# Transposing the row maxima with 128 columns of weights, in a new order of steps

## The diff under test

`maxT` now reads 128 columns of weights instead of 48. `mp` becomes a view of a tile that is two blocks longer, so the 128 columns that begin at a block's first one stay within the tile; the columns past the block's 48 give rows 48 to 127 of the output, which nobody reads. The two extra blocks are zeroed once by GpSimd. All ticks of `TIMES` are new; `FILL` and `FILL_SCORES` are as they were.

```diff
@@ TIMES: every row is new; six rows of 157
-    "load_x": [0, 8, 40, 28, 88, 312, 280, 284, 716, 1296, 1316, 1964, 1928, 2464, 3132, 4272],
+    "load_x": [0, 8, 16, 68, 112, 120, 448, 452, 724, 984, 1140, 1540, 2448, 3088, 3080, 4236],
-    "load_wd": [16],
+    "load_wd": [268],
-    "load_wgu": [48],
+    "load_wgu": [20],
-    "minusm": [84],
+    "minusm": [232],
-    "pickm": [104],
+    "pickm": [288],
-    "maxT": [396, 640, 968, 1108, 1448, 1880, 2340, 2780, 3296, 3720, 4200, 4700, 5160, 5696, 6076, 6576],
+    "maxT": [388, 636, 988, 1136, 1460, 1880, 2324, 2736, 3168, 3696, 4208, 4712, 5156, 5732, 6072, 6596],
@@
-        mp = ring(2, "mp", [P, TT, 2, 3, X], BF16)
+        mp_wide = ring(2, "mp", [P, TT + 2, 2, 3, X], BF16)
+        mp = [tile[:, 0:TT] for tile in mp_wide]
@@
+        mp_zeroed = sem("mp_zeroed")
@@
                     if b == 0:
                         pe.wait_ge(identb_done, 1)
+                        pe.wait_ge(mp_zeroed, 2)
                     pe.wait_ge(mp3_done, b + 1)
                     turn(a_empty)
                     for c in range(TT):
-                        mm = pe.matmul(bank_a[0:3 * H, c * P:(c + 1) * P], mp[b % 2][:, c].rearrange("p u a x -> p (u a x)"),
+                        mm = pe.matmul(bank_a[:, c * P:(c + 1) * P], mp_wide[b % 2][:].rearrange("p t u a x -> p (t u a x)")[:, 3 * H * c:3 * H * c + P],
                                        ident_bf[:], start=True, stop=True)
@@
             nc.gpsimd.iota(iota_i[:], pattern=[[1, E]], base=0, channel_multiplier=0).then_inc(iota_i_done, 1)
+            for r in range(2):
+                nc.gpsimd.memset(mp_wide[r][:, TT:], 0.0).then_inc(mp_zeroed, 1)
             pool.wait_ge(halves_done, 2)
```

More of the change, by code:

```diff
@@ L36 @@
 TIMES = {
-    "load_x": [0, 8, 40, 28, 88, 312, 280, 284, 716, 1296, 1316, 1964, 1928, 2464, 3132, 4272],
-    "xT": [4, 136, 252, 324, 480, 744, 1016, 1404, 1780, 2388, 2904, 3328, 3748, 4244, 4824, 5188],
+    "load_x": [0, 8, 16, 68, 112, 120, 448, 452, 724, 984, 1140, 1540, 2448, 3088, 3080, 4236],
+    "xT": [4, 124, 256, 324, 468, 752, 1024, 1400, 1804, 2372, 2844, 3228, 3864, 4288, 4828, 5268],
     "lay0a": [12],
-    "load_wd": [16],
-    "lay1": [20],
-    "stats1": [24, 52, 140, 148, 196, 416, 424, 532, 876, 1704, 1844, 2200, 2240, 3196, 3456, 4536],
@@ L43 @@
-    "aggr1": [32, 60, 156, 164, 236, 420, 540, 676, 1220, 1792, 1912, 2280, 2772, 3240, 3652, 4548],
+    "load_wgu": [20],
+    "lay1": [24],
+    "stats1": [28, 52, 128, 172, 184, 240, 496, 504, 868, 1508, 1520, 2144, 2648, 3276, 4076, 4568],
+    "aggr1": [32, 56, 136, 180, 216, 280, 644, 680, 892, 1544, 1996, 2672, 2764, 3808, 4424, 4976],
     "lay0b": [36],
-    "rstd1": [44, 72, 168, 180, 244, 456, 636, 916, 1632, 1872, 2128, 2436, 2928, 3400, 3940, 4656],
-    "load_wgu": [48],
-    "wqk": [56],
@@ L48 @@
[L48 to L51, removed]
-    "minusm": [84],
-    "load_wout": [92],
-    "sel1": [96],
-    "part1": [100, 176, 300, 400, 560, 848, 1056, 1592, 2072, 2532, 3092, 3532, 3912, 4400, 5004, 5424],
@@ L73 @@
-    "s1_1": [264, 460, 652, 920, 1120, 1468, 1896, 2328, 2812, 3152, 3684, 4176, 4684, 5216, 5668, 6092],
-    "qh_copy": [268],
[3 rows of a table removed]
[L78 to L81, removed]
[8 rows of a table removed]
-    "load_bias": [384],
@@ L91 @@
-    "max_7": [392, 604, 828, 1064, 1380, 1776, 2220, 2716, 3052, 3576, 4076, 4572, 5092, 5576, 6008, 6400],
-    "maxT": [396, 640, 968, 1108, 1448, 1880, 2340, 2780, 3296, 3720, 4200, 4700, 5160, 5696, 6076, 6576],
-    "msplit": [412, 616, 940, 1088, 1416, 1808, 2244, 2732, 3136, 3672, 4104, 4596, 5116, 5596, 6040, 6496],
-    "max_copy": [428, 648, 988, 1124, 1488, 1932, 2352, 2792, 3308, 3728, 4224, 4720, 5168, 5708, 6124, 6624],
-    "max_stack": [440, 660, 996, 1140, 1596, 2004, 2408, 2804, 3364, 3836, 4304, 4836, 5180, 5724, 6140, 6652],
[20 rows of a table removed]
@@ L116 @@
-    "pv_copy": [756, 948, 1348, 1700, 2156, 2608, 3044, 3588, 4008, 4512, 4920, 5376, 5824, 6256, 6628, 7132],
-    "osel": [772, None, None, None, None, None, None, None, None, None, None, None, None, None, None, 7168],
-    "recip": [784, 1116, 1548, 1976, 2376, 2836, 3232, 3788, 4240, 4748, 5212, 5624, 6088, 6512, 6804, 7236],
-    "norml": [804, None, None, None, None, None, None, None, None, None, None, None, None, None, None, 7260],
-    "proj": [812, 1396, 1732, 2192, 2612, 3140, 3492, 4036, 4500, 5000, 5440, 5868, 6300, 6708, 6988, 7268],
@@ L121 @@
-    "proj_copy": [820, 1408, 1756, 2212, 2628, 3156, 3508, 4052, 4524, 5020, 5456, 5884, 6312, 6728, 7008, 7292],
[6 rows of a table removed]
-    "pv_spill": [None, 960, 1372, 1724, 2180, 2684, 3064, 3600, 4040, 4532, 4936, 5396, 5844, 6272, 6644, None],
[3 rows of a table removed]
-    "den_load": [None, 1036, 1444, 1868, 2288, 2748, 3148, 3664, 4148, 4604, 5012, 5472, 5912, 6344, 6692, None],
-    "x3T": [1060, 1660, 2168, 2604, 3024, 3572, 4024, 4464, 4916, 5384, 5820, 6252, 6684, 6956, 7244, 7432],
-    "x3T_copy": [1068, 1688, 2196, 2616, 3032, 3584, 4064, 4472, 4932, 5412, 5836, 6268, 6688, 6972, 7248, 7448],
@@ L135 @@
-    "router": [1080, 1720, 2228, 2644, 3056, 3632, 4080, 4488, 4948, 5448, 5852, 6288, 6700, 6984, 7264, 7476],
-    "lg": [1112, 1736, 2252, 2660, 3076, 3648, 4116, 4508, 4956, 5460, 5876, 6304, 6712, 6992, 7272, 7496],
-    "rden_spill": [None, 1132, 1560, 1988, 2396, 2848, 3244, 3808, 4256, 4764, 5228, 5640, 6108, 6524, 6816, None],
-    "gu0": [1148, 1748, 2276, 2680, 3124, 3660, 4144, 4520, 4980, 5488, 5900, 6396, 6720, 7000, 7280, 7464],
-    "rwz": [1152],
[5 rows of a table removed]
-    "g_recip": [1216, 1856, 2484, 3036, 3180, 3812, 4452, 4724, 5140, 5544, 5976, 6364, 6824, 7032, 7300, 7532],
@@ L146 @@
-    "top": [1228, 1828, 2544, 2744, 3144, 3888, 4296, 4600, 5124, 5548, 5980, 6380, 6752, 7004, 7284, 7548],
-    "weights": [1232, 1924, 2536, 3048, 3192, 3916, 4496, 4760, 5328, 5652, 5988, 6388, 6840, 7036, 7312, 7544],
-    "tanh1": [1236, 1892, 2320, 2832, 3284, 3764, 4216, 4664, 5132, 5592, 6012, 6444, 6776, 7048, 7336, 7512],
-    "wT": [1252, 1948, 2648, 3096, 3408, 3932, 4528, 4856, 5360, 5692, 6004, 6416, 6856, 7056, 7332, None],
-    "w_spill": [1260, 1972, 2664, 3108, 3416, 4044, 4564, 4944, 5368, 5784, 6196, 6424, 6868, 7072, 7344, None],
@@ L151 @@
-    "rden_load": [None, 1268, 1636, 2056, 2480, 2932, 3348, 3872, 4348, 4884, 5300, 5752, 6168, 6588, 6888, None],
-    "pv_load": [None, 1280, 1564, 1940, 2452, 2944, 3340, 3824, 4284, 4652, 5320, 5492, 6120, 6456, 6704, None],
[4 rows of a table removed]
-    "norm": [None, 1368, 1708, 2164, 2580, 3084, 3440, 3976, 4448, 4964, 5408, 5828, 6260, 6672, 6952, None],
-    "gu2": [1376, 1916, 2404, 2852, 3280, 3760, 4252, 4660, 5136, 5588, 6000, 6504, 6800, 7128, 7324, 7504],
-    "w_load": [1388, 2188, 2776, 3172, 3604, 4152, 4616, 5032, 5496, 5928, 6292, 6536, 6932, 7116, 7384, None],
[15 rows of a table removed]
@@ L175 @@
-    "down": [1788, 2720, 3176, 3580, 4084, 4576, 5040, 5500, 5908, 6328, 6648, 6924, 7212, 7388, 7612, 7656],
-    "down_copy": [1840, 2796, 3228, 3668, 4128, 4628, 5088, 5560, 5960, 6376, 6696, 6960, 7256, 7564, None, None],
[5 rows of a table removed]
-    "store": [3432, 4264, 4544, 5796, 5776, 6212, 6220, 6432, 6676, 6828, 7184, 7428, 7640, 7688, 7692, 7700],
+    "rstd1": [40, 72, 160, 204, 264, 608, 656, 696, 956, 1592, 2552, 2828, 3544, 3832, 4580, 4996],
+    "lay2": [44],
+    "wqk": [48],
+    "apply1": [60, 88, 236, 312, 416, 708, 748, 940, 1152, 2100, 2812, 3084, 3768, 4080, 4684, 5196],
@@ new lines @@
+    "wv": [64],
+    "load_wout": [76],
+    "qk": [80, 144, 292, 380, 524, 844, 1056, 1512, 2048, 2412, 2900, 3300, 3908, 4348, 4928, 5400],
+    "xT_copy": [84, 132, 272, 340, 476, 768, 1032, 1432, 1852, 2396, 2868, 3252, 3888, 4308, 4864, 5284],
+    "sel1": [92],
+    "part1": [96, 156, 304, 392, 556, 860, 1072, 1620, 2120, 2496, 2916, 3368, 3928, 4364, 4956, 5456],
+    "rest1": [100, 164, 328, 396, 568, 880, 1096, 1696, 2192, 2548, 2936, 3452, 3964, 4372, 5032, 5488],
+    "va0": [104],
+    "v": [108, 196, 348, 428, 704, 964, 1244, 1716, 2228, 2584, 3076, 3540, 4012, 4468, 5072, 5608],
@@ new lines @@
+    "v_copy": [116, 212, 364, 436, 744, 980, 1380, 1780, 2240, 2604, 3124, 3672, 4072, 4592, 5108, 5620],
+    "part2": [140, 176, 344, 508, 584, 1004, 1248, 1732, 2224, 2564, 3032, 3496, 3980, 4636, 5048, 5504],
+    "part3": [148, 188, 356, 528, 588, 1012, 1280, 1772, 2272, 2632, 3192, 3576, 4004, 4668, 5172, 5600],
+    "sel2": [152],
+    "sel3": [168],
+    "va1": [192],
+    "kh_copy": [200],
+    "spill": [None, 208, 376, 540, 612, 1052, 1324, 1796, 2304, 2676, 3248, 3668, 4064, 4760, 5232, 5660],
@@ new lines @@
+    "selq": [220],
+    "kl_copy": [224],
+    "ql_copy": [228],
+    "minusm": [232],
[4 rows of a table added]
+    "load_wd": [268],
+    "qh_copy": [276],
+    "max_1": [284, 444, 672, 936, 1164, 1456, 1944, 2288, 2784, 3184, 3692, 4224, 4744, 5220, 5676, 6128],
+    "pickm": [288],
```

(43 more changed lines are left out.)

## The computation

```python
def attention(x, w_qkv, w_out):
    q, k, v = (to_heads(t) for t in split(x @ w_qkv, 3))        # 16 heads of 8
    attn = softmax(einsum('bhnd,bhmd->bhnm', q, k) / sqrt(128), axis=-1)
    return (einsum('bhnm,bhmd->bhnd', attn, v) -> (b, n, c)) @ w_out

def ffn(x):                                                     # E = 8, K = 2, F = 64, FS = 128
    top_v, top_i = top_k(xf @ Wr + expert_bias, 2)
    rw = scatter(softmax(top_v))
    out = sum_e rw[:, e] * ((silu(xf @ Wg[e]) * (xf @ Wu[e])) @ Wd[e])
    return out + (silu(xf @ Sg) * (xf @ Su)) @ Sd

x = x + layernorm(attention(layernorm(x), w_qkv, w_out))
x = x + layernorm(ffn(layernorm(x)))
```

## Where the time went without the edit

| | before |
|---|---|
| time, median of 3 runs | 360.78 us (360.42 to 360.80) |
| the profiled execution's time | 361.32 us |
| its span | 359.5 us |
| TensorE matmuls busy | 342.7 us (95%) |
| TensorE weight loads busy | 229.6 us (64%) |
| VectorE busy | 296.9 us (83%) |
| ScalarE busy | 262.5 us (73%) |
| GpSimd busy | 197.3 us (55%) |
| mean granted TensorE clock | 0.999 |
| HBM read, written | 26.91 MB, 18.04 MB |

### One profiled run, no edit

One profiled execution on the slowest core, in us unless ns is written; L12 is line 12 of the kernel. 1 busy time (PEld: TensorE's weight loads), 2 busy tenths in 40 slices (PEclk: granted clock), 3 DMA queues, 4 the chain that ended last, 5 costly groups with the idle time before them and its releaser, 6 DMA issues. The chain is left out here.

```text
span 359.5 us, 10067 instructions
## 1 busy us (share of the span) xinstructions
PE 342.7 (95%) x3288; PEld 229.6 (64%) x3288; DVE 296.9 (83%) x801; ACT 262.5 (73%) x501; POOL 197.3 (55%) x509
## 2 busy tenths in 40 slices
PE   8888999989999999999999999999999999999894
PEld 8756556444566556567575767575757476676683
DVE  5588877898889999999879798979898985656886
ACT  4663558778887999677798988898767879686340
POOL 7533030611756376274857565756745669659555
PEclk9999999999999999999999999999999999999999
DMA  5258758036673656566665554584858244222101
GB/s 156 58 138 184 179 138 147 31 105 142 182 181 107 141 148 176 164 126 168 137 178 123 149 152 98 158 174 113 193 133 185 61 127 122 66 78 77 60 17 58
DMA packets 63969, 46.10 MB, mean 128 GB/s; under 512 B 13014, under 2 KB 61014, under 8 KB 63918
## 3 DMA queue, kind: packets, MB, share of 16 engines
q1 hardware_dynamic: 63918, 45.47, 51.3%
HBM read 26.91 MB, written 18.04 MB: 125 GB/s over the span
## 5 line engine op out<-in xcount | busy, mean ns | idle before, releaser
L1105 DVE TENSOR_REDUCE mx<-sc 128x4 f32<-128x1024 f32 x128 | 154.2, 1217 | 19.2 <-PE sc L678 17.5
L928 ACT ACTIVATE pr<-sc 128x1024 f32<-128x1024 f32 x128 | 130.2, 1024 | 23.1 <-PE sc L694 22.6
L710 PE MATMUL pvp<-pr,va 128*32 128x256 f32 x1024 | 65.2, 384 | 0.0
L678 PE MATMUL sc<-ks,qs 48*128 48x256 bf16 x512 | 49.1, 272 | 3.0 <-DVE mx L1105 2.5
L872 PE MATMUL bank_d<-x3T,wg_sb 128*128 128x256 f32 x154 | 50.0, 406 | 0.8 <-DVE hidden L1217 0.7
L694 PE MATMUL sc<-qs,ks 51*128 51x256 bf16 x512 | 48.4, 273 | 0.3
L1358 POOL TENSOR_TENSOR hidden<-hidden,rwb 128x256 f32<-128x256 f32 x60 | 42.8, 731 | 5.7 <-DMA rwb<-rw_dram 5.7
L873 PE MATMUL bank_d<-x3T,wu_sb 128*128 128x256 f32 x154 | 45.8, 379 | 0.0
L710 PEld LDWEIGHTS pvp<-pr,va 128*32 128x32 f32 x1024 | 28.3, 109 | 23.6 <-issue 9.0
L1272 POOL TENSOR_TENSOR rstd<-vareps,mhalf 128x2 f32<-128x2 f32 x60 | 41.9, 698 | 0.0
L1011 ACT ACTIVATE th<-bank_d 128x256 f32<-128x256 f32 x77 | 29.3, 383 | 15.4 <-PE bank_d L873 14.3
(11 more groups left out here) (145 smaller groups left out, 511.2 us busy)
## 6 DMA issues: line engine op xcount, KB each, us to landing
rwb<-rw_dram SPq DMA_DIRECT2D x30, 256.0 KB, 4.5
qk_dram<-parts SPq DMA_DIRECT2D x30, 192.0 KB, 2.5
qs<-qk_dram SPq DMA_DIRECT2D x30, 192.0 KB, 4.5
ks<-qk_dram SPq DMA_DIRECT2D x30, 192.0 KB, 4.6
qk_dram<-parts SPq DMA_DIRECT2D x30, 128.0 KB, 2.3
pv_dram<-pv_sb SPq DMA_DIRECT2D x14, 256.0 KB, 2.2
x_sb<-in_L_attn_x_dram SPq DMA_DIRECT2D x16, 128.0 KB, 2.6
qk_dram<-parts SPq DMA_DIRECT2D x30, 64.0 KB, 2.0
```

Of the source, the lines that this page charges most:

```text
L678: mm = pe.matmul(sc[pair][:, u, c, :], q[rows, s, c * P:(c + 1) * P], k[rows, s, :], start=True, stop=True)
L710: mm = pe.matmul(pvp[32 * j:32 * j + 32, g, :], values[:, X * c + 4 * g + j, 32 * tt:32 * tt + 32], pr[:, k, c * N:(c + 1) * N], start=(tt ...
L928: nc.scalar.activation(pr[:, 2 * s:2 * s + 2, :].rearrange("p k n -> p (k n)"), sc[PAIR["s2", b, s]][:].rearrange("p u c n -> p (u c n)"), ...
L1105: nc.vector.tensor_reduce(mx[b % 2][:, :, :, s].rearrange("p c u -> p u c"), sc[PAIR["s1", b, s]][:], AX.X, ALU.max).then_inc(max_done, 1)
```

## Timing with the edit

Slower: a run takes 1.2% more time than it did.

The changed kernel takes 365.48 us (median of 6 runs, 363.81 to 368.12) against 361.01 us for the kernel before on the same chips (6 runs, 360.42 to 362.64). The ratio is 1.012, with a 95% interval of 1.0085 to 1.0155: slower by 4.5 us between the medians. The profiled execution took 368.12 us, near the top of that range; two executions whose mean granted clock was 0.999 took 364.21 and 364.48 us.

A forecast was written before the change was run, and what follows sets the result against it. The prediction took TensorE to bound the kernel. It added 0.6 us for the transposes, 0.5 us for new waits in the middle and 0 for the ends to 360.8 us: about 361.9 us, range 357.5 to 366.0 us.

The forecast's parts named there:

- the transposes: 32 matmuls of 219 ns whose weight loads grow from 48 to 128 columns: 0 to 1 us lost, 0.6 in the sum.
- the start of the kernel: First 15 us, TensorE idle for 2.8 us: new order may gain or lose a microsecond or two at both ends, counted 0.
- The opening of a gap on TensorE by a wait for VectorE's maxima or a DMA: Anywhere in the new order: a larger loss is possible if such a wait idles TensorE; no size or chance of its own.
- What bounds the kernel: Between 120 and 240 us TensorE is busy for 119.7 of 120 us at full clock; the other engines keep room.
- The two memsets: Small GpSimd fills before its first moments, covered by a 1.22 us wait for VectorE there: no cost.
- the later fill of the minus-ones: Set later where GpSimd sits idle for 2.32 us before it needs the third parts; part of the 0 for the ends.
- The clock: Granted clock 1.00 at start and middle, 0.96 only in the last stretch: nothing to win from a fuller array.
- The rest of the order: In the middle, in-order TensorE with 0.3 us of slack in 120 us can only lose: about 0.5 us of new waits.

## Looking back

### Why the prediction was right in its direction, and where its steps failed

The kernel became slower, from 361.01 to 365.48 us. The forecast was 361.9 us with a range of 357.5 to 366.0 us and odds of one half for slower. The direction was right and the range held the time near its upper end, but the sum had 1.1 us of loss where 4.5 us were measured. Part of that is luck: 0.6 of the 1.1 us stood for the transposes, which cost nothing, and the start of the kernel, which lost most, stood at 0. The opening of a gap on TensorE by a wait for VectorE's maxima or a DMA was named as a way to a larger loss, without a size or a place, and that is what happened.

**Main cause.** The new order of the steps made the kernel slower, not the wide transposes: with the transposes alone it ran at 0.9986 of the time before (0.9974 to 0.9998), with the new order alone at 1.0171 (1.0141 to 1.0202). The loss has two parts. With the first 90 us put back into the old order a ratio of 1.0054 was left, where the trace shows 2.4 us of new waits of TensorE in the middle; with only those 90 us in the new order it was 1.0074, from DMAs that go out late in the one queue.

**What bounds the kernel.** The forecast took TensorE as the bound, busy for 119.7 of 120 us in the middle. That held: the order that left it idle for 2.9 of 180 us in the middle, and not for 0.55 us, cost time.

**The transposes (forecast 0 to 1 us lost; measured 0.1 to 0.9 us gained).** This term was mis-sized. It took 135 ns for a bf16 load of 128 columns, from 130 ns for 112 columns. The load took 96 to 98 ns, no more than the 100 ns for 48 columns. The trace of the kernel before could have told: it has over a thousand bf16 loads of 128 columns, for the scores, at 94 ns each. One of their two groups:

```profile
L678 PEld LDWEIGHTS sc<-ks,qs 48*128 48x128 bf16 x512 | 18.7, 94 | 23.2 <-DVE mx L1105 10.2
```

The Trainium skill ("TensorE: Matmul & The Clock Gate", Weight-path perf modes — Fast Weight Load (FWL) and DoubleRow) states that the faster weight load is on when there are 128 weights of a type that isn't f32; the measured durations agree (98 ns for 128 columns in bf16, 130 for 112). The two memsets took 0.43 us together and ended before GpSimd's first moments, as forecast.

**The start (forecast 0; measured a ratio of 1.0074, about 2.7 us).** This is the step that failed. The forecast looked at the compute engines, and took the later fill of the minus-ones as harmless because GpSimd idles there. The fill did no harm: it was done at 21.56 us. But the load of the minus-ones also moved, to directly ahead of the DMA that carries the maxima (32.59 us, and 22.93 us before), and the loads of x for elements 6 and 7 to directly behind it. All of them share one queue. TensorE waited 1.01 us for the maxima and 1.41 us for VectorE, which stood in its order at statistics on that x. With only four ticks of DMA issues changed (x of 6 and 7, the down weights, the minus-ones), both waits were gone and the kernel took 363.37 us, a ratio of 1.005, as with the whole start put back (1.0054). That shows the queue to be the cause at the start. Which of the four moves does most of it is not settled: the down weights moved alone gave nothing (1.0155), and three kernels that moved x, alone or with others, placed one load of x ahead of the ScalarE step it waits for, and so held the queue for up to 4.45 us.

**The clock (forecast: nothing to win; measured: it can fall, at a cost that is not isolated).** The granted clock was 1.00 before, so the forecast dropped the subject. Behind the two gaps it fell to 1.2 GHz in the profiled execution, and 16 matmuls took 1.93 us in place of 1.07 us. It need not fall: with only the load of the down weights moved earlier, an execution had nearly the same gaps (1.02 and 1.21 us), kept the full clock and had a span of 362.6 us. The changed kernel's times spread over 363.81 to 368.12 us. Two executions at a mean clock of 0.999 took 364.21 and 364.48 us, so some 3.3 us of the loss over 361.01 us are there with next to no half clock. Whether the remaining 1.1 us of the median come from the clock is not shown: the fastest execution, of 363.81 us, had a mean clock of 0.993. In the kernel before the clock hardly told on the time: over the four groups of runs, 17 executions at mean clocks of 0.991 to 0.992 had a median of 361.4 us, and 19 at 0.998 or more one of 361.2 us; only one, at 0.987, took 364.36 us.

**The rest of the order (forecast 0.5 us; measured a ratio of 1.0054, about 2 us).** The mechanism, new waits in the middle, was right and the size off by a factor of four. The waits of TensorE from 120 to 300 us in the kernel after, of which the kernel before has none in the same list:

```profile
PE sc L696 <- DVE mx L1108: 0.9, 2, 0.5
PE bank_a L738 <- POOL mp L1328: 0.7, 1, 0.7
PE bank_d L901 <- POOL hidden L1363: 0.6, 1, 0.6
PE bank_d L866 <- ACT x3T L1003: 0.2, 1, 0.2
```

Three different engines are late once or twice each, for 2.4 us in total. With the first 90 us in the old order the same four waits are there; with all but the first 90 us in the old order one of 0.2 us is left. Which single ticks open them was not tried.

### What to carry to other kernels

When a whole order is laid out anew, look first at the queue of DMA issues: what stands directly ahead of a transfer that TensorE needs, and what each issue itself waits for, since one that waits holds all behind it (4.45 us here for two issues that otherwise take 0.93 us). A change of size and a new order should be timed apart; here one was worth at most -0.3% and the other +1.7%. Before a duration is drawn out from a neighbouring size, look for the same size elsewhere in the trace. A clock that is full in one profiled execution is not free of risk: ask which new gap on TensorE might take it down.

### What was not expected of the hardware

A bf16 weight load of 128 columns took 96 to 98 ns, that of 48 columns 100 ns and one of 112 columns 130 ns, so fewer columns are not always quicker to load. Gaps of 1.0 and 1.2 to 1.4 us on TensorE were followed by half clock in one execution and not in another of nearly the same order. And the two issues of the maxima took 2.98 us directly behind the minus-ones, but 1.50 us where those had gone out earlier.
